# The second mixture of experts on chosen rows: scatter by expert, 79 row tiles, scatter back

**Profile.** The page is one execution under the profiler, slowest core; times in us unless marked ns, Lnnn a source line. Parts: engine busy times, 40 slices in busy tenths (PEclk is TensorE's granted clock), DMA queues, the critical chain, the costliest instruction groups (busy, mean ns, idle before and its releaser), DMA issues.

```text
span 698.3 us, 9388 instructions
## 1 busy us (share of the span) xinstructions
PE 641.7 (92%) x3018; PEld 483.0 (69%) x3018; DVE 435.6 (62%) x867; ACT 264.4 (38%) x557; POOL 51.0 (7%) x42
## 2 busy tenths in 40 slices
PE   5999899999867676984999999999999999999997
PEld 2544787888544444763788888888888888888885
DVE  7798755555776666582566556666655566556664
ACT  0200444333366565531333333334333333343332
POOL 3576020000000020010000000000000000000000
PEclk9999999999879988998999999999999999999999
DMA  7210204332000010005554444444444554444431
GB/s 245 63 47 24 83 23 139 105 110 82 12 0 3 1 46 1 0 24 149 133 130 111 109 109 107 105 105 111 110 110 108 118 111 110 110 110 106 105 83 61
DMA packets 23862, 59.72 MB, mean 86 GB/s; under 512 B 2713, under 2 KB 8889, under 8 KB 23713
## 3 DMA queue, kind: packets, MB, share of 16 engines
q1 hardware_dynamic: 21777, 56.44, 32.5%
q10 hardware_dynamic: 2064, 3.01, 1.3%
HBM read 56.90 MB, written 2.55 MB: 85 GB/s over the span
## 4 chain that ended last, share of the span: by engine, by line
PE 72%; DVE 14%; DMA 5%; issue 4%; ACT 4%; DVEq 1%; SPq 0%; ACTq 0%
PE psum L949 44%; PE psum L969 21%; DMA comb_rows<-arena 3%; DVE arena L585 3%; PE psum L1103 2%; ACT arena L476 2%; PE psum L1090 2%; DMA w_raw<-in_w_dram 1%; DVE arena L819 1%; PE psum L889 1%; DVE bnst L564 1%; DVE X L609 1%; DVE arena L827 1%; DMA X<-in_x_dram 1%; PE psum L1123 1%
## 5 line engine op out<-in xcount | busy, mean ns | idle before, releaser
L949 PE MATMUL psum<-xT_hi,w_hi 128*128 128x512 f32 x472 | 188.5, 399 | 14.1 <-DVE arena L724 9.0
L949 PE MATMUL psum<-xT_hi,w_lo 128*128 128x512 f32 x472 | 188.7, 400 | 0.0
L949 PE MATMUL psum<-xT_lo,w_hi 128*128 128x512 f32 x472 | 187.6, 397 | 0.0
L722 DVE TENSOR_TENSOR arena<-arena 128x512 f32<-128x512 f32 x104 | 72.0, 692 | 167.5 <-ACT arena L394 156.0
L394 ACT ACTIVATE arena<-psum 128x512 f32<-128x512 f32 x118 | 70.4, 598 | 228.4 <-PE psum L949 228.3
L949 PEld LDWEIGHTS psum<-xT_hi,w_hi 128*128 128x128 f32 x472 | 89.6, 190 | 37.8 <-issue 13.2
L949 PEld LDWEIGHTS psum<-xT_lo,w_hi 128*128 128x128 f32 x472 | 89.4, 189 | 21.6
L949 PEld LDWEIGHTS psum<-xT_hi,w_lo 128*128 128x128 f32 x472 | 89.3, 189 | 21.4
L399 ACT CAST h_hi<-arena 128x512 fp32r<-128x512 f32 x118 | 72.9, 618 | 75.7 <-DVE arena L724 63.1
L969 PE MATMUL psum<-h_hi,w_hi 128*128 128x512 f32 x236 | 93.0, 394 | 0.0
L969 PE MATMUL psum<-h_lo,w_hi 128*128 128x512 f32 x236 | 93.0, 394 | 0.0
(11 more groups left out here) (120 smaller groups left out, 529.0 us busy)
## 6 DMA issues: line engine op xcount, KB each, us to landing
arena<-comb_rows SPq DMA_DIRECT2D x52, 512.0 KB, 3.6
w_raw<-in_w_dram SPq DMA_DIRECT2D x57, 384.0 KB, 5.1
arena<-lag_rows_dram SPq DMA_DIRECT2D x16, 128.0 KB, 2.9
comb_rows<-arena SPq DMA_DIRECT2D x1, 1320.0 KB, 14.1
V<-in_ctx_v_dram ACTq DMA_DIRECT2D x1, 1088.0 KB, 7.5
X<-in_x_dram ACTq DMA_DIRECT2D x2, 512.0 KB, 4.4
arena<-in_ctx_T_rev_dram SPq DMA_DIRECT2D x2, 512.0 KB, 4.5
KBD<-in_ctx_T_dram SPq DMA_DIRECT2D x16, 64.0 KB, 2.7
```

What stands on the lines that cost most here:

```text
L722: dve.tensor_tensor(hh[:, cols], sg[:, cols], cb[slot][:, cols], ALU.mult).then_inc(q["sc_done"], 1)
L949: mm = pe.matmul(bank[2 * h + g], wp[:, w], xp[:, c, x], start=m == 0, stop=m == 3 * KT - 1)
```

**Starting point.**

- time, median of 3 runs: 698.56 us (698.28 to 700.56)
- time of the profiled execution: 700.15 us
- its span in the profile: 698.3 us
- TensorE busy, matmuls: 641.7 us, 92%
- VectorE busy: 435.6 us, 62%
- ScalarE busy: 264.4 us, 38%
- GpSimd busy: 51.0 us, 7%
- moved by DMA: 59.72 MB in 23,862 packets
- second mixture, from its first product to the end: 276.5 to 698.3 us

**Computes.**

```python
scores = jax.nn.sigmoid(xf @ w_router)
sfc = scores + corr_bias
# the 4 best of 8 groups by the sum of their two best, then the 6 best experts in them
_, topk_idx = jax.lax.top_k(masked, 6)
topk_w = jnp.take_along_axis(scores, topk_idx, axis=1)
combine = jnp.zeros((T, 32)).at[jnp.arange(T)[:, None], topk_idx].add(topk_w)
g = jnp.einsum('th,ehm->etm', xf, gate_w)
u = jnp.einsum('th,ehm->etm', xf, up_w)
eo = jnp.einsum('etm,emh->eth', jax.nn.silu(g) * u, down_w)
routed = jnp.einsum('te,eth->th', combine, eo)
shared = jax.nn.silu(xf @ sh_gate_w) * (xf @ sh_up_w) @ sh_down_w
x = x + jnp.tanh(g_ffn[1]) * (routed + shared)
```

**Modification.** The second mixture works on rows of chosen (token, expert) pairs. After the router, matmuls with triangular matrices rank every chosen pair within its expert. GpSimd scatters each token's row, with its number and its 32 combine weights (289 words), to six places in DRAM, in the region of 1,024 rows that each expert has (48 indirect DMAs of 128 rows). The regions are filled with zeros earlier, by 32 DMAs of 1.18 MB from ScalarE's queue. A table made on the chip tells for each of 79 tiles (the most that 6,144 pairs can need) the first row, the place of the combine weight and the expert. For each tile SyncE loads 128 rows of 257 words, 128 single combine weights and the expert's down weights, at addresses from registers. TensorE turns the rows, multiplies by the expert's gate and up weights, which lie resident in SBUF (11.5 MB) and are addressed by a register, turns the hidden values and multiplies by the down weights. GpSimd adds the tile's rows to one of two sums in DRAM by an accumulating indirect DMA, alternating; tile t waits for tile t-2. The first sum starts as the tokens plus the shared expert's output, the second as zeros. All products of the second mixture are plain f32 matmuls, the shared expert's too. At the end both sums are read back, added and stored. Helpers and table arithmetic are left out below.

```diff
+E1, M1, K1 = EXPERTS[1], HID[1], TOPK[1]
+SH1 = SHARED[1] * P
+H2 = M1 // 2
+SLOTS = (T * K1 - E1) // P + E1
+REGION = T
+ROW = D + 1 + E1
+FAR = float(1 << 17)
+XG, WD, YB = 4, 4, 4
...
+        w_shared = sb("w_shared", [P, SHARED[1], WCOLS])
...
+        w_gu = sb("w_gu", [P, KT, 2, E1 * M1])
...
+        slots_dram = nc.dram_tensor("slots_dram", (E1 * REGION + 1, ROW), F32, kind="Internal").ap()
+        sums_dram = [nc.dram_tensor(f"sums_dram{k}", (T + P, D), F32, kind="Internal").ap() for k in range(2)]
...
+        R_GU, R_HT, R_XT, R_Y = [0, 1], [2, 3], [4, 5], [6, 7]
+        groups_of_4 = SLOTS // 4 - 1
...
+            sp.dma_start(w_shared[:], a["w1"][0:SHARED[1]].rearrange("n p c -> p n c")).then_inc(in_shared, 16)
...
+            for j in range(4):
+                n = ROUTED[1] // 4
+                for g in range(2):
+                    for t in range(KT):
+                        c = (g * KT + t) * P
+                        src = a["w1"][SHARED[1] + n * j:SHARED[1] + n * (j + 1), :, c:c + P].rearrange("n p c -> p n c")
+                        dst = w_gu[:, t, g, n * P * j:n * P * (j + 1)].rearrange("p (n c) -> p n c", c=P)
+                        sp.dma_start(dst, src).then_inc(in_gu, 16)
...
+            slots_flat = slots_dram.rearrange("r c -> (r c)")
+            w1_rows = a["w1"].rearrange("n p c -> (n p) c")
+
+            def slot_loads(t, k):
+                if not isinstance(t, int) or t >= XG:
+                    sp.wait_ge(r_xT, t - (XG - 1))
+                    sp.wait_ge(r_id, t - (XG - 1))
+                r = sp.value_load(table[0][:, bass.ds(t, 1)], min_val=0, max_val=E1 * REGION - P)
+                sp.dma_start(xg[k], slots_dram[bass.ds(r, P), 0:D + 1]).then_inc(x_in[k], 16)
+                if not isinstance(t, int) or t >= XG:
+                    sp.wait_ge(r_h, t - (XG - 1))
+                w = sp.value_load(table[1][:, bass.ds(t, 1)], min_val=0, max_val=(E1 * REGION - P) * ROW + ROW - 1)
+                sp.dma_start(wg[k], slots_flat[bass.ds(w, P * ROW)].rearrange("(p c) -> p c", c=ROW)[:, 0:1],
+                             allow_slow_non_contiguous=True).then_inc(x_in[k], 16)
+                if not isinstance(t, int) or t >= WD:
+                    sp.wait_ge(r_y, t - (WD - 1))
+                e = sp.value_load(table[2][:, bass.ds(t, 1)], min_val=0, max_val=(E1 - 1) * M1)
+                sp.dma_start(wd[k][0:H2], w1_rows[bass.ds(e + SH1, M1), GU:].rearrange("(c p) d -> p c d", p=H2)).then_inc(d_in[k], 16)
+
+            sp.wait_ge(table_ready, 1)
+            sp.wait_ge(sent, 16 * B * K1)
+            for t in range(4):
+                slot_loads(t, t)
+            with sp.Fori(1, groups_of_4 + 1) as i:
+                for k in range(4):
+                    slot_loads(4 * i + k, k)
+            for t in range(4 * (groups_of_4 + 1), SLOTS):
+                slot_loads(t, t % 4)
...
+                sp.wait_ge(sum_done[k], 16 * ((SLOTS + 1 - k) // 2))
             for q in range(B // 2):
-                sp.wait_ge(x_new, 8 + q + 1)
+                sp.dma_start(X[:, 2 * q:2 * q + 2, :], sums_dram[0][2 * q * S:2 * (q + 1) * S].rearrange("(b s) d -> s b d", b=2)).then_inc(
+                    sum_read[q], 16)
...
+            pool.wait_ge(emptied, 16 * E1)
+            pool.wait_ge(pos_ready, 1)
+            for b in range(B):
+                for k in range(K1):
+                    pool.indirect_dma_start(slots_dram, bass.IndirectOffsetOnAxis(ap=pos[:, b, k:k + 1], axis=0), rows[:, b, :],
+                                            None).then_inc(sent, 16)
+
+            def add_slots(t, k):
+                pool.wait_ge(r_id, t + 1)
+                pool.wait_ge(r_y_kept, t + 1)
+                if t > 1:
+                    pool.wait_ge(sum_done[k % 2], 16 * (t // 2))
+                pool.indirect_dma_start(sums_dram[k % 2], bass.IndirectOffsetOnAxis(ap=idx[k], axis=0), yR[k], None,
+                                        compute_op=ALU.add).then_inc(sum_done[k % 2], 16)
+
+            pool.wait_ge(sum_in[0], 16 * (1 + B // 2))
+            pool.wait_ge(sum_in[1], 16)
+            for t in range(SLOTS):
+                add_slots(t, t % 4)
...
+            def empty(e):
...
+                    for e in range(2):
+                        empty(2 * t + (e + 4))
...
+            def slots_silu(t, k):
+                act.wait_ge(r_gu, t + 1)
+                if not isinstance(t, int) or t > 1:
+                    act.wait_ge(r_h, t - 1)
+                act.activation(sgR[k % 2], bank[R_GU[k % 2]][:, 0:M1], ACT.Silu).then_inc(r_silu, 1)
+
+            def slots_turned(t, k):
+                act.wait_ge(r_xT, t + 1)
+                if not isinstance(t, int) or t > 1:
+                    act.wait_ge(r_gu, t - 1)
+                act.copy(xTg[k % 2], bank[R_XT[k % 2]][:, 0:D].rearrange("p (c s) -> p c s", c=KT)).then_inc(r_xT_kept, 1)
+
+            def slots_out(t, k):
...
+            def shared_hidden(b):
+                dve.wait_ge(s_gu, 2 * b + 2)
+                dve.wait_ge(s_silu, b + 1)
+                if b > 1:
+                    dve.wait_ge(s_hT, b - 1)
+                dve.tensor_tensor(hS[b % 2].rearrange("p n c -> p (n c)"), sgS[b % 2], bank[S_GU[b % 2][1]][:, 0:SH1],
+                                  ALU.mult).then_inc(s_h, 1)
+
+            def shared_added(b):
+                dve.wait_ge(s_y, b + 1)
+                dve.scalar_tensor_tensor(out=X[:, b, :], in0=bank[S_Y][:, 0:D], scalar=tgates[:, 3:4], in1=X[:, b, :],
+                                         op0=ALU.mult, op1=ALU.add).then_inc(s_added, 1)
...
+            def take_best(values, marked):
+                for b in range(B):
+                    chain.add(dve.max(out=top8[:, b, :], in_=values[:, b, :]))
+                chain.wait()
+                for b in range(B):
+                    chain.add(dve.match_replace(marked[:, b, :], top8[:, b, :], values[:, b, :], TAKEN))
+                chain.wait()
...
+            def choose_experts():
+                take_best(choice, chosen)
+                dve.tensor_scalar(sel_bf, chosen[:, :, 0:E1], 3.2e38, None, ALU.is_ge).then_inc(sel_ready, 1)
+                chain.add(dve.scalar_tensor_tensor(out=rows[:, :, D + 1:], in0=chosen[:, :, 0:E1], scalar=3.2e38, in1=rt[0],
+                                                   op0=ALU.is_ge, op1=ALU.mult))
...
+            def positions():
+                dve.wait_ge(ranked, 1)
+                at = bank[RANK][:, 0:B * E1].rearrange("p (b e) -> p b e", b=B)
+                link(dve.tensor_tensor(rt[2], eneg[:].unsqueeze(1).broadcast_to([P, B, E1]), at, ALU.subtract))
+                dve.wait_ge(sel_ready, 1)
+                link(dve.tensor_tensor(rt[3], rt[2], sel_bf, ALU.mult))
+                for b in range(B):
+                    chain.add(dve.max(out=keys[:, b, :], in_=rt[3][:, b, :]))
+                chain.wait()
+                dve.tensor_scalar(pos, keys, -1.0, FAR, ALU.mult, ALU.add).then_inc(pos_ready, 1)
...
+            def slot_ids(t, k):
+                column = bass.ds(t, 1)
+                dve.wait_ge(x_in[k], 32 * (t // 4 + 1) if isinstance(t, int) else 8 * (t - k) + 32)
+                if not isinstance(t, int):
+                    dve.wait_ge(sum_done[k % 2], 8 * (t - k) + 16 * (k // 2 - 1))
+                elif t >= YB:
+                    dve.wait_ge(sum_done[k % 2], 16 * (t // 2 - 1))
+                dve.tensor_scalar(idx[k], xg[k][:, D:D + 1].bitcast(U32), lowest_id[:, column], highest_id[:, column],
+                                  ALU.max, ALU.min).then_inc(r_id, 1)
+
+            def slots_hidden(t, k):
+                slot_ids(t, k)
+                dve.wait_ge(r_silu, t + 1)
+                if not isinstance(t, int) or t > 1:
+                    dve.wait_ge(r_hT, t - 1)
+                dve.scalar_tensor_tensor(out=hR[k % 2], in0=sgR[k % 2], scalar=wg[k], in1=bank[R_GU[k % 2]][:, M1:2 * M1],
+                                         op0=ALU.mult, op1=ALU.mult).then_inc(r_h, 1)
+
+            def slots_turned(t, k):
+                dve.wait_ge(r_hT, t + 1)
+                if not isinstance(t, int) or t > 1:
+                    dve.wait_ge(r_y, t - 1)
+                dve.tensor_copy(hTR[k % 2][0:H2], bank[R_HT[k % 2]][0:H2, 0:2 * P].rearrange("p (c s) -> p c s", c=2)).then_inc(
+                    r_hT_kept, 1)
...
+            def logits_rows(h):
+                pe.wait_ge(x1_full, KT * (h + 1))
+                for b in range(h * HB, (h + 1) * HB):
+                    for c in range(KT):
+                        mm = pe.matmul(bank[LOGITS[1]][:, b * E1:(b + 1) * E1], xT[:, c, b * S:(b + 1) * S], wr[1][:, c, :],
+                                       start=c == 0, stop=c == KT - 1)
+                return mm
...
+            def shared_gate_up(b):
+                if b > 1:
+                    pe.wait_ge(s_h, b - 1)
+                for g in range(2):
+                    for c in range(KT):
```

(245 more changed lines are left out.)

461 lines of the change are left out of this document (265 added, 196 removed).

**Effect.** Run time went up by 7.7%.

The changed kernel took 753.74 us (750.6 to 754.84, 4 runs) beside 698.42 us before: 1.0771 times as long, 95% interval 1.0741 to 1.08. The span of the profiled execution is 752.1 us.

The account below looks back on a forecast made before the run. The prediction took serial scatters, then tiles paced at 3.3 us by TensorE, SyncE's loads and accumulating scatters, as the bound: 375 (last scatter landed) + 5 (fills, weights) + 260 (tiles) + 10 (end) = 650 us, range 590 to 730.

Parts of the forecast that it names:

- That 420 us of products would go: Second mixture: computing all 32 experts for all 1,024 tokens, though a token uses six, is removed, about 420 us.
- the fills load queues that were mostly idle then; I give them 5 us: Ahead of the second mixture: 38 MB of zeros and 11.5 MB of resident weights cost only 5 us.
- a tile of 3.3 us, 260 us in all: Second mixture's 79 tiles of 128 rows: 3.3 us taken for each, 260 us in all.
- TensorE's products: Within a tile: plain f32 products and four turned blocks take 2.6 us, 205 us over all tiles.
- SyncE's instruction stream: Within a tile: three small loads at 0.65 us each, with their register loads, make about 2.7 us.
- The accumulating scatters: End of each tile: 5 to 6 us from issue to landing, two in flight, so about 3 us a tile.
- The scatters by expert: Ahead of the tiles: 48 serial GpSimd scatters from about 305 us, estimated 1.4 us each, last landing near 375 us.
- The shared expert: Ahead of the tiles: 4.4 us for a block of tokens, 35 us in all, ending near 320 us.
- The final stretch: After the tiles: last scatters, reading the sums back and storing, 10 us.
- The stated way of ending slower: GpSimd's descriptor work or read-modify-write: tile 4.5 us, first scatter 2 us, about 770 us; slower given 0.20.

**Why the prediction was wrong.**

**The outcome and its main cause.** Kernel before 698.4 us, changed kernel 753.7 us, forecast 650 us. The loss against before is the traffic of the zero fills: 32 DMAs write 37.9 MB, 28 of them before or while the first mixture streams its weights. With the fills cut to about 8.4 MB, in 36 DMAs at nearly the same places, the kernel took 700.7 us, within 0.3% of before. The 384 KB weight loads of the first mixture landed after 10.2 us with all fills, 3.7 us with the few and 3.0 us before the change; attention ended at 324.1, 272.1 and 276.1 us. That the second mixture itself then gained nothing (428 us against 422 us), where a gain of 53 us was forecast, is above all the price of its tiles: 3.9 us each where 3.3 us were forecast.

**That 420 us of products would go: right, but the gain was used up inside the mixture.** The second mixture took 422 us before and 428 us after. The expected saving went to the 48 serial scatters with the routing ahead of them and to the 79 tiles of 3.91 us.

**The step that failed first: "the fills load queues that were mostly idle then; I give them 5 us".** Measured 48 us in the profile's stages. The DMA busy share of before in this stretch was 0.37 of the whole (121 GB/s). But a step of the first mixture lasted 8.4 us, and in the changed kernel each weight load was issued only 1.8 to 2.0 us after the one before it had landed; so, as an estimate from these two numbers, a landing could grow from 3.0 us to about 6.5 us before the step grew with it. Two fills a step add 2.4 MB; with the step's own 0.9 MB that is 3.3 MB, and at the 250 GB/s that the queues moved there it takes 13 us, about the 12 us that a step became. The bytes and the length of a step could have been read from the kernel before, and the comparison was not made: idle share was taken for spare capacity. The Trainium skill says in "DMA: Bandwidth & Descriptors", section "Issuing engines are not separate DMA queues", that DMAs of the scalar, sync and gpsimd engines run on the same 16 DMA engines and interleave. This agrees: with all fills issued by ScalarE, weight loads issued by SyncE landed after 10.2 us, against 3.7 us with few fills and 3.0 us with none. The fills had a second way to delay that the prediction left out as well: their issues, 0.55 us each otherwise, took up to 5.8 us and held ScalarE for about 22 us of the chain of waits.

**The term that was mis-sized most: a tile of 3.3 us, 260 us in all.** Measured 3.91 us, and 326.7 us from the first tile's load to the landing of the last one's scatter. Of the 67 us too many 48 are the pace. Nearly all of the rest is the first tile, which took 17.8 us from its load to its scatter where the forecast had 3.3 us, and the 3.8 us in which the last scatter landed. TensorE's products were well priced (2.6 us forecast, 2.8 us in the chain of waits once SyncE was no longer the bound). What set the tile was SyncE's instruction stream. The prediction had priced it at 2.7 us, as three plain issues of 0.65 us plus a little for the registers; each load took 1.3 us instead: 0.27 to 0.44 us of register load, 0.35 us of issue, and the rest register arithmetic and the gaps between instructions. In mid-loop the chain of waits lay wholly in these instructions. With one of the three loads moved to ScalarE's queue the tile fell to 3.46 us and the kernel to 714.2 us. The next bound is TensorE, which stops 0.7 us before the product whose address comes from a register; the prediction left this stop out, and no run shows what causes it.

**The accumulating scatters: rightly no bound.** They took 1.56 us of GpSimd and 4.3 us to land, where 5 to 6 us were forecast. Replacing them by plain scatters left a tile at 3.90 us and the kernel at 754.3 us.

**The scatters by expert: priced a little high.** 1.26 us each, where 1.4 us were estimated; 60.6 us in all, on the path. The shared expert, forecast to end 44 us after attention, ended 55 us after it, at 379.4 us, still under the scatters. From the end of attention to the first tile's load it took 89 us, where 99 us were forecast. The final stretch, 12 us after the last scatter landed, was forecast as 10 us.

**The sum again.** 276 + 48 (attention later) + 89 (to the first tile) + 327 (tiles) + 12 (end) = 752 us. The forecast had 276 + 5 + 99 + 260 + 10 = 650 us. The fills account for 43 of the missing 102 us, the tiles for 67; the scatters gave 10 back. The stated way of ending slower was GpSimd's descriptor work or the read-modify-write, at 770 us: the time came near by luck, for neither was the cause.

**Check of the two causes.** With the fills cut to about 8.4 MB and one load of each tile moved to ScalarE's queue the kernel took 663.2 us, 5.3% faster than before. That it lies near the 650 us forecast is in part luck. The tiles, from the first load to the landing of the last scatter, still took 287 us where 260 us were forecast; attention ended 8 us earlier than the forecast had it, and the stretch to the first tile's load was 10 us shorter.

**What to carry to other kernels.**

Before adding traffic to a stage whose queues look idle, divide all bytes of one loop step by the rate that the trace shows and compare with the step's length; a DMA share of 0.37 did not leave room for 3.6 times the bytes. Where an engine issues loads at addresses from registers, price each with its register load and its arithmetic (here 1.3 us, against 0.35 us for the issue alone), and spread them over two queues. More buffers were not tried; the four that were there did not keep the loads ahead, since the issuing engine was the late one. Work that is sparse in arithmetic can still be long in serial small steps: 48 scatters and 79 tiles, at 1.3 and 3.9 us, took as long as the dense product that they replaced.

**What the runs showed of the hardware.**

- An issue on ScalarE's queue that takes 0.55 us for a fill of 1.18 MB (median), or 0.34 us for one of 148 KB, took up to 5.8 us when many large DMAs were under way, and the chain of waits ran through it. With small fills the four issues at the same place took 0.57 us each.
- An indirect scatter of 128 rows of 1,156 bytes takes 0.96 us of GpSimd plus 0.30 us between two; an accumulating one of 1,024-byte rows takes 1.56 us and lands after 4.3 us, where the plain one takes 0.97 us and lands after 2.4 us.
- A register load from SBUF took 0.27 to 0.44 us on SyncE, 0.46 us on ScalarE (with the down weights' load moved there), and on TensorE's queue 0.32 us in the changed kernel and 0.43 us with that load moved (medians of 79).
- TensorE's clock was down when the tiles began: after its long idle time during the scatters (it had no record between 379 and 416 us) the gate/up products of the first tiles took 2.71 us, later 1.45 us. The granted clock is 0.50 from 416 to 425 us, which is 1.2 GHz, and 1.00 from 450 to 500 us, which is 2.4 GHz. This is a part of the 17.8 us that the first tile took.
